# First routing: token rows kept in order and an index formed by TensorE, in place of rows scattered into expert slots

## The edit

Routing a now writes its rows in token order to a DRAM array, table, with one plain transfer per group, and no longer scatters them. For each choice of a token, slot number modulo 128 and slot number divided by 128 are taken. VectorE forms a 128-column row that holds the token number (plus one) at the first of these (lane), GpSimd a 160-column row that holds 1 at the second (tile), and TensorE sums their outer products over all tokens in one PSUM array pM: entry (p, t) is the token in slot 128 t + p. Slots left empty get the number of a spare, zero row. In experts a GpSimd fetches the rows of a block by this index from table into SBUF (got), the last four words are read there, and 32 small transfers per block from SBUF to SBUF make the exchanged 32 x 32 pieces that 8 loads per block made before. The array slots_a and its empty rows are gone. The empty rows of slots_b, the copy of x to acc_a and the weights of the mixing stage are issued between the groups of routing a; the masks and the centring of Wv move from the end of routing a to the last pass of VectorE's expert loop.

```diff
...
+    c(pool.iota(S.counted[:, 0:E * SLABS], pattern=[[1, E * SLABS]], base=0, channel_multiplier=0))
+    c(pool.iota(S.counted[:, E * SLABS:2 * E * SLABS], pattern=[[0, E], [P, SLABS]], base=T + 1,
+                channel_multiplier=1))
+    c(pool.iota(S.counted[:, 2 * E * SLABS:], pattern=[[P, NT]], base=1, channel_multiplier=1))
...
-sidx = [sb(f"sidx{u}", [P, GQ, TOPK], U32) for u in range(RING)]
+sidx = sb("sidx", [P, GQ * TOPK], mybir.dt.int32)
+part_i = sb("part_i", [P, 2, GQ * TOPK], mybir.dt.int32)
+part_of = [sb(f"part_of{u}", [P, 2, GQ * TOPK]) for u in range(2)]
+lane = [sb(f"lane{u}", [P, GQ * TOPK, P]) for u in range(2)]
+tile = [sb(f"tile{u}", [P, GQ * TOPK, E * SLABS]) for u in range(2)]
+vacant = sb("vacant", [P, E * SLABS])
...
+pM = ps("pM", [P, E * SLABS])
+counting = S.numbers[:, 0:E * SLABS]
+spare_number = S.numbers[:, E * SLABS:2 * E * SLABS]
+token_number = S.numbers[:, 2 * E * SLABS:]
...
+        def write_rows(g):
+            sp.wait_ge(xn_ready, g + 1)
+            sp.wait_ge(row_ready, g + 1)
+            sp.dma_start(table_grp[g], row[g % RING][:, :, :]).then_inc(tabled[g % RING], 16)
...
+        sp.dma_start(S.table[T:, :].rearrange("(j p r) d -> p j (r d)", p=P, r=2),
+                     S.empty[:, :, :].rearrange("p (j r) d -> p j (r d)", r=2)).then_inc(spares_tabled, 16)
+        for g in range(NG):
+            write_rows(g)
+            if g + XRING < NG:
+                load(g + XRING)
+            if g < PAIRS:
+                S.empty_rows(sp, "b", g)
+            elif g < PAIRS + KEEPS:
+                keep_x(g - PAIRS)
+            elif g == PAIRS + KEEPS:
+                for a in "ab":
+                    sp.dma_start(S.acc[a][T:, :].rearrange("(j p) d -> p j d", p=P),
+                                 S.empty[:, :, 0:D]).then_inc(S.kept, 16)
+                for dst, src in S.mix.loads:
+                    sp.dma_start(dst, src).then_inc(weights_loaded, 16)
+        sp.wait_ge(spares_tabled, 16)
+        for u in range(RING):
+            sp.wait_ge(tabled[u], NG // RING * 16)
+        sp.wait_ge(weights_loaded, 16 * len(S.mix.loads))
...
-        def masks():
...
-        def centre_wv():
...
+            c(dve.tensor_scalar(part_i[:, 0, :], sidx[:, :], P - 1, None, ALU.bitwise_and))
+            c(dve.tensor_scalar(part_i[:, 1, :], sidx[:, :], 7, None, ALU.logical_shift_right))
...
+            if g >= 2:
+                dve.wait_ge(tiles_ready, (g - 1) * GQ * TOPK)
+            dve.tensor_copy(part_of[u][:, :, :], part_i[:, :, :]).then_inc(parts_ready, 1)
...
+        def lanes(g):
+            u = g % 2
+            dve.wait_ge(parts_ready, g + 1)
+            if g >= 2:
+                dve.wait_ge(placed, g - 1)
+            for n in range(GQ * TOPK):
+                dve.tensor_scalar(lane[u][:, n, :], counting[:, 0:P], part_of[u][:, 0, n:n + 1],
+                                  token_number[:, g * GQ + n // TOPK:g * GQ + n // TOPK + 1],
+                                  ALU.is_equal, ALU.mult).then_inc(lanes_ready, 1)
...
-        masks()
-        centre_wv()
+            if s >= 0:
+                lanes(s)
+        dve.wait_ge(placed, NG)
+        c(dve.scalar_tensor_tensor(out=vacant[:, :], in0=pM[:, :], scalar=0.0, in1=spare_number,
+                                   op0=ALU.is_equal, op1=ALU.mult))
+        c.settle()
+        c(dve.scalar_tensor_tensor(out=S.index[:, :], in0=vacant[:, :], scalar=-1.0, in1=pM[:, :],
+                                   op0=ALU.add, op1=ALU.add))
...
+        def place(g):
+            u = g % 2
+            pe.wait_ge(lanes_ready, (g + 1) * GQ * TOPK)
+            pe.wait_ge(tiles_ready, (g + 1) * GQ * TOPK)
+            for n in range(GQ * TOPK):
+                t = pe.matmul(pM[:, :], lane[u][:, n, :], tile[u][:, n, :], start=(g == 0 and n == 0),
+                              stop=(g == NG - 1 and n == GQ * TOPK - 1))
+            t.then_inc(placed, 1)
...
-            u = g % RING
-            pool.wait_ge(xn_ready, g + 1)
-            pool.wait_ge(row_ready, g + 1)
-            S.apart(pool)
-            for q in range(GQ):
-                if g * GQ + q < SLABS and q % 2 == 0:
-                    pool.wait_ge(S.emptied[tag][(g * GQ + q) // 2], 16)
-                for k in range(TOPK):
-                    pool.indirect_dma_start(
-                        S.slots[tag][:, :], bass.IndirectOffsetOnAxis(ap=sidx[u][:, q, k:k + 1], axis=0),
-                        row[u][:, q, :], None, bounds_check=E * CAP - 1,
-                        oob_is_err=False).then_inc(scattered[u], 16)
-        for u in range(RING):
-            pool.wait_ge(scattered[u], NG // RING * 16 * GQ * TOPK)
+            u = g % 2
+            pool.wait_ge(parts_ready, g + 1)
+            if g >= 2:
+                pool.wait_ge(placed, g - 1)
+            for n in range(GQ * TOPK):
+                pool.tensor_scalar(tile[u][:, n, :], counting, part_of[u][:, 1, n:n + 1], None,
+                                   ALU.is_equal).then_inc(tiles_ready, 1)
...
+TABLE = tag == "a"
+tails = None if TABLE else [sb(f"tails{u}", [P, 2 * UNITS, ROW - D]) for u in range(2)]
+got = [sb(f"got{b}", [P, SIZES[b] // P, ROW]) for b in range(BLOCKS)] if TABLE else None
+where = [sb(f"where{u}", [P, 2 * UNITS], U32) for u in range(2)] if TABLE else None
...
+def tail(u, m, item):
+
+    if TABLE:
+        return got[m // 2][:, m % 2 * 2:m % 2 * 2 + 2, item]
+    return tails[u][:, 2 * m:2 * m + 2, item - D]
+
+def move(eng, b, j, n):
+
+    src = got[b][n * BLK:(n + 1) * BLK, :, :]
+    dst = xq[b][j * BLK:(j + 1) * BLK, :, :].rearrange("i k (q t) -> i k q t", t=P)
+    for k in range(DC):
+        cs = slice(k * P + j * BLK, k * P + j * BLK + BLK)
+        eng.dma_start(dst[:, k, :, n * BLK:(n + 1) * BLK], src[:, :, cs]).then_inc(xq_loaded[b], 16)
...
+            if TABLE:
+                sp.wait_ge(gathered[b], e * (SIZES[b] // P * 16) + SIZES[b] // P * 16)
+                for n in range(QUADS):
+                    for j in range(QUADS):
+                        move(sp, b, j, n)
+                return
...
-        load(0, 0, 0, (0,))
+        if TABLE:
+            sp.wait_ge(gathered[0], SIZES[0] // P * 16)
+            for n in range(QUADS):
+                for j in range(2):
+                    move(sp, 0, j, n)
+        else:
+            load(0, 0, 0, (0,))
...
+        if TABLE:
+            act.wait_ge(gathered[0], SIZES[0] // P * 16)
+            for n in range(QUADS):
+                for j in range(2, QUADS):
+                    move(act, 0, j, n)
...
+        def gather(i, u, b):
+            if due(i * NU + (u - 1) * UNITS + units(b)[-1] + 1):
+                pool.wait_ge(xp_free, i * NU + ((u - 1) * UNITS + units(b)[-1] + 1))
+            if b == 0:
+                pool.tensor_copy(where[u][:, :],
+                                 S.index[:, bass.ds((i * 2 + u) * SLABS, SLABS)]).then_inc(located, 1)
+                pool.wait_ge(located, i * 2 + u + 1)
+            S.apart(pool)
+            for q in range(SIZES[b] // P):
+                at = b * (FULL // P) + q
+                pool.indirect_dma_start(
+                    got[b][:, q, :], None, S.table[:, :],
+                    bass.IndirectOffsetOnAxis(ap=where[u][:, at:at + 1], axis=0),
+                    bounds_check=T + CAP - 1).then_inc(gathered[b], 16)
...
+                i1, u1 = (i, 1) if u == 0 else (i + 1, 0)
+                ahead = TABLE and not (last and u == 1)
+                if ahead:
+                    gather(i1, u1, 0)
...
+                if ahead:
+                    gather(i1, u1, 1)
                 if tag == "a" and first and u == 0:
                     pool.wait_ge(S.kept, 16 * (KEEPS + 2))
                 for m in units(0):
                     send(i, u, m)
+                if ahead:
+                    gather(i1, u1, 2)
...
+        if TABLE:
+            for b in range(BLOCKS):
+                gather(0, 0, b)
...
-            dve.scalar_tensor_tensor(out=gate[m][:, :], in0=tails[u][:, 2 * m:2 * m + 2, FIRST - D],
-                                     scalar=S.iota_f[:, bass.ds(i * 2 + u, 1)], in1=tails[u][:, 2 * m:2 * m + 2, GATE01 - D],
+            dve.scalar_tensor_tensor(out=gate[m][:, :], in0=tail(u, m, FIRST),
+                                     scalar=S.iota_f[:, bass.ds(i * 2 + u, 1)], in1=tail(u, m, GATE01),
                                      op0=ALU.is_equal, op1=ALU.mult).then_inc(gate_part, 1)
-            dve.tensor_copy(to[m][:, :], tails[u][:, 2 * m:2 * m + 2, TOKEN - D].bitcast(U32))
+            dve.tensor_copy(to[m][:, :], tail(u, m, TOKEN).bitcast(U32))
             dve.wait_ge(gate_part, i * NU + n + 1)
-            dve.tensor_tensor(gate[m][:, :], gate[m][:, :], tails[u][:, 2 * m:2 * m + 2, GATE1 - D], ALU.add).then_inc(xp_free, 1)
+            dve.tensor_tensor(gate[m][:, :], gate[m][:, :], tail(u, m, GATE1), ALU.add).then_inc(xp_free, 1)
...
+        MASKS = (8, 12, 15, 18, 20, 23)
+        c_ = Chain(dve, mask_chain)
```

(143 more changed lines are left out.)

## The program it belongs to

```python
x = x + 0.5 * ffn(layernorm(x), ...)     # 16 experts, top 2, capacity 1280 rows each
x = x + attn(layernorm(x), ...)
x = x + 0.5 * ffn(layernorm(x), ...)

def ffn(x, router_w, router_b, w1, b1, w2, b2):
    logits = x2d @ router_w.T + router_b              # (8192, 16)
    vals, idx = top_k(logits, 2); gates = softmax(vals)
    pos = running count of earlier choices of the same expert
    kept = pos < 1280; gates = renormalised over the kept choices
    slot = expert * 1280 + pos
    packed[slot] = x2d[token]                         # (16, 1280, 256), empty slots zero
    h = gelu(packed @ w1 + b1); y = h @ w2 + b2       # 256 -> 1024 -> 256 per expert
    out[token] = sum over its 2 choices of gate * y[slot]
```

## Baseline

| what | value |
|---|---|
| time, median of 3 | 2988.13 us (2985.68 to 2989.63) |
| the profiled execution: time, span | 2989.22 us, 2987.5 us |
| granted TensorE clock over the span | 0.981 |
| constants and routing a | 0 to about 237 us |
| experts a, first matmul to about the last | 251 to about 1160 us, PE busy 904.97 of 909.00 us, DMA share 0.49 |
| busy over the span | PE 2708.1, DVE 1928.9, ACT 1651.5, POOL 1098.0 us |
| moved by transfers | 281.23 MB, 398487 of 541567 packets under 512 B |

### One profiled run, no edit

One profiled execution on the slowest core, in us unless ns is written; L12 is line 12 of the kernel. 1 busy time (PEld: TensorE's weight loads), 2 busy tenths in 40 slices (PEclk: granted clock), 3 DMA queues, 4 the chain that ended last, 5 costly groups with the idle time before them and its releaser, 6 DMA issues. The chain is left out here.

```text
span 2987.5 us, 63574 instructions
## 1 busy us (share of the span) xinstructions
PE 2708.1 (91%) x21994; PEld 2158.7 (72%) x21994; DVE 1928.9 (65%) x4588; ACT 1651.5 (55%) x2813; POOL 1098.0 (37%) x1011
## 2 busy tenths in 40 slices
PE   6636999999999996899999999984999999999998
PEld 6635888888888884456666666653888888888886
DVE  5644666666666663578888888863666666666664
ACT  5524666566566553356565565542656656666663
POOL 2671323323323222444655656532332232222223
PEclk9999999999999997899999999996999999999999
DMA  9935454454454444600111111015445445445445
GB/s 339 315 123 121 82 93 83 83 93 78 86 94 78 87 59 112 221 16 27 50 51 40 55 36 54 32 53 113 84 85 93 78 86 94 78 87 96 76 75 157
DMA packets 541567, 281.23 MB, mean 94 GB/s; under 512 B 398487, under 2 KB 503707, under 8 KB 541056
## 3 DMA queue, kind: packets, MB, share of 16 engines
q1 hardware_dynamic: 479200, 202.41, 27.3%
q0 software_dynamic: 57888, 75.16, 14.8%
q10 hardware_dynamic: 4224, 0.52, 0.1%
HBM read 150.57 MB, written 146.41 MB: 99 GB/s over the span
## 5 line engine op out<-in xcount | busy, mean ns | idle before, releaser
L771 POOL DMA_INDIRECT acc_a<-ae_ob,ae_to x160 | 259.6, 1622 | 677.0 <-ACT ae_ob L720 568.8
L771 POOL DMA_INDIRECT acc_b<-be_ob,be_to x150 | 243.8, 1625 | 641.9 <-ACT be_ob L720 591.7
L738 ACT ACTIVATE be_h<-be_pH,b 128x512 f32<-128x512 f32 (+1 forms) x384 | 236.8, 617 | 354.4 <-PE be_pH L665 334.5
L738 ACT ACTIVATE ae_h<-ae_pH,b 128x512 f32<-128x512 f32 (+1 forms) x384 | 236.7, 616 | 345.3 <-PE ae_pH L665 329.6
L1479 POOL TENSOR_TENSOR m_xf<-m_tmp,m_xT 128x512 f32<-128x512 f32 x160 | 181.1, 1158 | 176.1 <-DVE m_tmp L1187 79.4
L1508 POOL DMA_INDIRECT slots_b<-m_row,m_sidx x128 | 141.4, 1104 | 204.0 <-issue 145.3
L1771 PEld LDWEIGHTS m_PP<-m_RP,m_KS 64*64 64x64 f32 x6656 | 115.9, 135 | 90.5 <-issue 89.4
L470 POOL DMA_INDIRECT slots_a<-ar_row,ar_sidx x128 | 126.0, 985 | 100.1 <-issue 73.2
L1771 PE MATMUL m_PP<-m_RP,m_KS 64*64 64x64 f32 x6656 | 130.4, 221 | 27.6 <-DVE m_A L1217 27.5
L665 PE MATMUL ae_pH<-ae_xT0h,ae_w_0h 128*128 128x512 f32 (+1 forms) x256 | 88.1, 344 | 73.1 <-DVE ae_xT0l L847 71.2
L1187 DVE SCALAR_TENSOR_TENSOR m_tmp<-m_B,m_ch,m_xx 128x512 f32<-128x512 f32 x160 | 114.0, 741 | 47.8 <-PE m_B L1881 31.4
(11 more groups left out here) (346 smaller groups left out, 8721.8 us busy)
## 6 DMA issues: line engine op xcount, KB each, us to landing
ae_stage<-in_w SPq DMA_DIRECT2D x64, 512.0 KB, 3.6
be_stage<-in_w SPq DMA_DIRECT2D x64, 512.0 KB, 3.6
slots_a<-empty SPq DMA_DIRECT2D x5, 4160.0 KB, 25.6
slots_b<-empty SPq DMA_DIRECT2D x5, 4160.0 KB, 31.3
ae_xq<-slots_a SPq DMA_DIRECT2D x252, 64.0 KB, 2.7
be_xq<-slots_b SPq DMA_DIRECT2D x252, 64.0 KB, 2.6
ar_xin<-in_x SPq DMA_DIRECT2D x16, 512.0 KB, 10.7
m_xin<-acc_a SPq DMA_DIRECT2D x16, 512.0 KB, 5.0
```

Source lines behind the costliest of these rows:

```text
L738: t = act.activation(dst[:, 0:SIZES[b]], pH[c % 2][:, 0:SIZES[b]], ACT.Gelu, bias=S.b1[:, bass.ds(i * (2 * FC) + (u * FC + f), 1)])
L771: pool.indirect_dma_start(S.acc[tag][:, :], bass.IndirectOffsetOnAxis(ap=to[m][:, q:q + 1], axis=0), ob[m][:, q, :], None, bounds_check=T ...
```

## On the chip

Run time went up by 12.1%.

| | before | after |
|---|---|---|
| time, median of 4 | 2988.71 us (2985.68 to 2989.63) | 3351.41 us (3343.87 to 3354.3) |
| ratio | | 1.1212, 95% interval 1.119 to 1.1233 |
| span of the profiled execution, mean granted TensorE clock | 2987.5 us, 0.981 | 3342.1 us, 0.92 |
| first matmul of experts a | 251.0 us | 235.0 us |
| experts a, first to last matmul | 909 us, 56.8 per expert | 1288 us, 80.5 per expert |

The kernel is 12% slower, and all of the loss lies in experts a: +379 us there, against -16 us before it and some -8 us behind it.

The account below looks back on a forecast made before the run. GpSimd's indirect writes were taken to bound the first routing, and TensorE, narrowly, the expert loop. Routing -33 us, later first matmul +8, zeroing moved out of the mix stage -4: about -29 us, so 2959 us, range 2925 to 3010.

Parts of the forecast that it names:

- GpSimd bounds the routing: First routing: GpSimd's 128 indirect writes bound it; without them VectorE or TensorE does, ending near 204 us, 33 us earlier.
- The forecast's sum: First routing, per group: about 8.5 us, with added VectorE 2.3 us and TensorE 3.0 us, about 11.5 us; 184 for 16.
- The eight added VectorE operations per group: First routing: eight operations of 128 columns, priced by the nearest row at 293 ns, add 2.3 us per group.
- The eight added matmuls: First routing: eight fp32 matmuls per group, priced by the nearest row at 372 ns, add 3.0 us.
- The first matmul loses 8 us of this again: Start of experts a: index copy, four gathers and 16 moves on each of two queues delay the first matmul about 8 us.
- A move costs the queue about 0.5 us: Expert loop: 96 moves replace 24 loads, about 48 us of issue in an expert of about 57 us; TensorE stays bound.
- the 3 us for the other loads: Expert loop: some 3 us per expert for issuing the other loads, beside about 48 us for the moves.
- The rival: Expert loop: at 0.62 us a move the queue needs about 62 us, 5 over TensorE; kernel about 3039 us; slower 0.25.
- The row that it leaned on: Rival's evidence from another stretch of the earlier profile: sixteen loads took 21.06 us, read as 1.3 us each.
- Clearing the second slot array outside the mixing stage: Mix stage: zeroing the second slot table leaves it, worth perhaps 4 us.

## Review

### Why the prediction of a gain turned into a loss of 12%

The prediction was 2959 us, a range up to 3010, and a chance of 0.7 for faster; the kernel took 3351.41 us instead of 2988.71.

**The main cause: one queue has to issue 96 small transfers per expert.** In the first experts stage SyncE's queue carries both the pieces of the experts' input and the weights, in order. It issued 24 loads from DRAM per expert before and issues 96 moves now (the transfers from got to xq, both in SBUF). Where they wait for nothing, 32 moves took 20.63 us, 0.645 us each, so 96 take 62 us, and an expert's matmuls need 56.8 us. When the same bytes went in 24 copies instead of 96 moves, the kernel took 3057.9 us instead of 3351.4, and an expert 62.6 us instead of 80.5. When only the loads of the kernel before were cut from 24 to 96 per expert, it went from about 2988 to 3125.4 us (one run), with no other part of the change.

**The second cause: the queue also stands still until the gathers have landed** (GpSimd's indirect fetches of token rows from table into got). It waited 12.5 us for them in one turn of 81.3 us. A gather may start only when the last reader of its buffer is done, stands on GpSimd behind the result writes, which wait for ScalarE (514.4 us between 400 and 1400 us), and ScalarE waits for weights that stand in SyncE's queue behind the moves. By this order of the waits the delay feeds itself; that is argued from the list of waits, and no run takes the loop apart. With 96 moves taken from a constant tile, so without this wait, an expert took 70.6 us (one run); with 24 copies and no wait 57.2 us and the kernel 2968.8 us, faster than before by 0.6%. So the two causes account for the loss of the stage but for 0.4 us per expert: without both, 80.5 us become 57.2, against 56.8 before. They overlap: taking away the first alone brings 17.8 us, the second alone 9.9, and the second still 5.4 us once the first is gone.

The Trainium skill, "DMA: Bandwidth & Descriptors", section "Issuing engines are not separate DMA queues", says that starting transfers from several engines only saves the time in which a sequencer initiates them, "which is usually small relative to the DMA itself". In this trace one move takes 0.645 us of the queue, and it is the sum over 96 that exceeds the 56.8 us of an expert. For one transfer the trace agrees: in the run with 24 copies a 64 KB copy took 0.70 us to issue and 2.8 us from issue to landing (median). The section "Anatomy of one DMA — SWDGE (gpsimd) path" of the same page says that a semaphore is waited for on the issuing sequencer before the dispatch; for SyncE's queue the trace agrees: 64 moves with waits of 3.6 and 7.5 us among them took 52.31 us instead of 41, and the weights behind them were issued later by as much.

Step by step:

- *GpSimd bounds the routing; without its writes VectorE or TensorE does, and the stage ends near 204 us instead of 237.* Right in kind, close in size. From 60 to 200 us a group took about 11.4 us (616 matmul records, 50 per group, in 140 us), where 11.5 were forecast; the token index was ready at 198.5 us, and experts a issued its first weights at 208.1 us. The forecast's sum went by TensorE, but VectorE was the fuller of the two, busy 119.91 of those 140 us (89.44 before) against TensorE's 108.88. The eight added VectorE operations per group took 403 ns each, not 293, and kept it busy 2.5 us per group, where 2.3 were forecast. The eight added matmuls were put at 8 times 372 ns, 3.0 us; the profile has 16 overlapping records for them, and they kept TensorE busy 3.5 us (55.6 / 16), so this price was near by luck. GpSimd's eight operations, 683 ns each, had no term. The granted clock fell to 0.72 in the routing (100 to 150 us), where it was 1.00 before; the prediction did not have that, and what it cost was not measured by itself.
- *The first matmul loses 8 us of this again.* It came 26.9 us after the stage's first weight issue against 13.0 before, so 14 us. The 16 moves on ScalarE's queue took 11.09 us before its first weight cast. Net: 235.0 us instead of 251.0, a gain of 16 us where 25 were forecast.
- *A move costs the queue about 0.5 us, 96 of them 48 us, so TensorE stays the bound, narrowly.* This is the step that failed. The 0.5 us was taken from eight loads from DRAM that took 4.61 us, which is 0.58 us each: unrounded, 96 of them make 55 us, and with the 3 us for the other loads the queue was already over the 57 us of an expert. Loads of 16 KB from DRAM do take 0.506 us where nothing holds them up, but moves from SBUF to SBUF take 0.645 us, and 62 us is over the bound instead of under it. The wait for the gathers in this queue had no term in the loop at all: 9.9 us per expert beside the 96 moves. The margin was also too thin to be called one: even at 0.506 us, the kernel before with 96 loads took 65.0 us per expert, because waits for buffers, which 24 loads hide, no longer fit between 96; ScalarE then waited 92 us for weights between 300 and 1250 us, and not at all with 24 loads.
- *The rival: at 0.62 us per move the queue is 5 us over TensorE, and the kernel takes 3039 us.* It had the right mechanism and nearly the right price, and its size was much too small, 5 us per expert where 23.7 were lost. It left out the forecast's own 3 us for the other loads, the wait for the gathers in the same queue and the loop through ScalarE and GpSimd. The row that it leaned on, sixteen loads in 21.06 us, is no price of 1.3 us each: the first eight took 4.05 us, 0.506 each, and then the queue waited for the last reader of a buffer (waits of the kernel before, 441.7 to 463 us):

```profile
SPq L599 <- DVE ae_gate L858: 12.6, 1, 12.6
```

- *Clearing the second slot array outside the mixing stage is worth 4 us.* From the last matmul of experts a to the first of experts b, 899 us became 896 us; what the clearing did in it was not measured by itself.

What the rest of the change is worth once the moves are out of the way shows in the run with 24 copies and no wait, 2968.8 us: about 20 us. That kernel leaves out the exchange of blocks and the experts' input, so it is no version of the change, only its measure.

### What to carry to other kernels

Count transfers per queue as one counts matmuls: number of issues times the pitch at which that queue issues that kind of transfer (0.5 us from DRAM, 0.65 us from SBUF to SBUF here), plus the waits that stand in it, against the time of one turn of the loop. A sum just below the bound is no margin: 49 us of loads and 3 us of other issues, 52 in all, already made a turn of 56.8 us into one of 65.0, as weights stood behind data in the same queue, and a late weight stops ScalarE and through it everything else. A layout that removes 128 indirect writes at the cost of four times as many transfers in the main loop gains once per kernel and pays once per expert.

### What the runs showed of the hardware that was not expected

The issue cost hardly follows the size: 16 KB over 32 partitions took 0.645 us from one issue to the next, 64 KB over 128 partitions 0.70 us (5.56 / 8). It differs with what the transfer connects: the sequencer's own time was 317 ns for 16 KB from DRAM to SBUF and 601 ns for 16 KB from SBUF to SBUF (medians of 1520 each). SBUF as a source is not dear by itself, for the rows that the changed kernel writes from SBUF to DRAM, 520 KB at a time, took 406 ns:

```profile
L232 SPq DMA_DIRECT2D table<-ar_row x16: 359/406/8565, 39.7 to 202.5; - x16
```

Why a move from SBUF to SBUF costs nearly twice as much as a load was not tried; these transfers also differ in how their access patterns are laid out.
